# A recommender tower: the top network in 128-row chunks of paired 64-output matmuls, and one layer's sums on ScalarE

## The edit

The chunks become 128 rows each, eight of them: steps 0 to 2, and then two steps each; the last one holds steps 15 and 16. Each chunk has three pieces (layer 1, layer 2, last layer) in place of five. Each matmul of the top network is split into two of 64 outputs, one for each half of the output partitions, over 128 columns. In the last layer h2 is stationary and the one column of weights moves, so that the result stands as 128 partitions x 1 and is stored without a transposing pattern. The piece of layer 2 of the last chunk but one stands ahead of the last interaction layer, and its last layer before that layer's fourth group. ScalarE sums interaction layer 1, with an accumulating activation for each pair of rows, in every step but the last. The loads of the top network's weights are issued one or two steps earlier.

```diff
-CHUNKS = [(0, 5), (5, 9), (9, 13), (13, 16), (16, 17)]
+CHUNKS = [(0, 3)] + [(s, s + 2) for s in range(3, STEPS, 2)]
...
-FIRST_A, FIRST_B, SECOND_A, SECOND_B, THIRD = range(5)
+FIRST, SECOND, THIRD = range(3)
 PIECES = {}
 for c, (_, end) in enumerate(CHUNKS[:FINAL]):
-    for piece in (FIRST_A, FIRST_B, SECOND_A, SECOND_B, THIRD):
-        PIECES.setdefault(end + min(piece, CHUNKS[c + 1][1] - end - 1), []).append((c, piece))
+    for piece in (FIRST, SECOND, THIRD):
+        if end + piece < LAST:
+            PIECES.setdefault(end + piece, []).append((c, piece))
+PIECES[LAST] = [(FINAL - 1, SECOND), (FINAL - 1, THIRD)]
+
+GROUP_OF = {(FINAL - 1, THIRD): 3}
...
+        hidden1_ps = [x0g_ps[:, 0, CHUNK_B * j:CHUNK_B * (j + 1)] for j in range(H1_TILES)]
+        hidden2_ps = [x0g_ps[:, 1, CHUNK_B * j:CHUNK_B * (j + 1)] for j in range(H2_TILES)]
+        output_ps = x0g_ps[:, 1, CHUNK_B * H2_TILES:CHUNK_B * H2_TILES + 1]
...
                 layer(s, 2, x2_ps)
-                sums(s, 1)
+            sums(LAST, 1)
             sums(LAST, 2)
...
+            def sums1(s):
+
+                act.wait_ge(relu_done[1], s + 1)
+                for b in range(ROWS_OF[s] // 2):
+                    cols, at = slice(DIM * b, DIM * (b + 1)), FIRST_ROW[s] // 2 + b
+                    made = act.activation(spare[:, cols], relu[:, 1, cols], ACT.Copy, accum_out=z[:, 1, at:at + 1])
+                made.then_inc(act_summed1, 1)
...
-                act.activation(y_sb[:, 0:n], ps, ACT.Copy).then_inc(mlp_act, 1)
-                act.wait_ge(mlp_act, PIECES_OF_CHUNK * (c + 1))
-                act.dma_start(out[first:first + n, :].rearrange("b o -> o b"), y_sb[:, 0:n]).then_inc(stored, 16)
+                act.activation(y_sb[:], ps, ACT.Copy).then_inc(mlp_act, 1)
+                act.wait_ge(mlp_act, taken)
+                act.dma_start(out[first:first + n, :], y_sb[:]).then_inc(stored, 16)
...
             for s in range(STEPS):
-                for c, piece in PIECES.get(s, []):
-                    if piece == FIRST_A:
-                        mlp_input(c, range(3))
                 if s < LAST:
                     place_x0g(s + 1)
                     square(s + 1)
+                for c, piece in PIECES.get(s, []):
+                    if piece == FIRST:
+                        mlp_input(c, range(3))
                 finish(s, 1, x2_ps, x2_sb)
                 if s < LAST:
                     finish(s + 1, 0, x1_ps, x1_sb)
                 for c, piece in PIECES.get(s, []):
                     take(c, piece)
-                if s == LAST:
-                    mlp_input(FINAL, range(2))
+                if s < LAST:
+                    sums1(s)
+                else:
+                    mlp_input(FINAL, (2, 0, 1))
                 finish(s, 2)
             last_chunk()
...
+            def by_halves(ps, w, moving, first, final):
+
+                for h in range(2):
+                    made = pe.matmul(ps[MAPS * h:MAPS * (h + 1)], w[:, MAPS * h:MAPS * (h + 1)], moving, start=first,
+                                     stop=final)
+                return made
+
+            def third(ps):
+
+                for h in range(2):
+                    rows = slice(MAPS * h, MAPS * (h + 1))
+                    for k in range(H2_TILES):
+                        made = pe.matmul(ps[rows], h2[:, k, rows], wt3_sb[:, k:k + 1], start=k == 0,
+                                         stop=k == H2_TILES - 1)
+                return made
...
+                    for j in range(H1_TILES):
+                        out_f = slice(P * j, P * (j + 1))
+                        by_halves(hidden1_ps[j][:, 0:n], wt1a_sb[:, out_f], zt_a[:, 0:n], True, False)
+                        made = by_halves(hidden1_ps[j][:, 0:n], wt1b_sb[:, out_f], zt_b[:, first:first + n], False, True)
+                elif piece == SECOND:
...
+                    for j in range(H2_TILES):
+                        for k in range(H1_TILES):
+                            made = by_halves(hidden2_ps[j][:, 0:n], wt2_sb[:, k, P * j:P * (j + 1)], h1[:, k, 0:n],
+                                             k == 0, k == H1_TILES - 1)
...
-                    if piece == THIRD:
-                        between.setdefault(4, []).append((c, piece))
-                    elif piece in (SECOND_A, SECOND_B) and (c, FIRST_B) in PIECES[s]:
-                        between.setdefault(2, []).append((c, piece))
+                    if (c, piece) in GROUP_OF:
+                        between.setdefault(GROUP_OF[c, piece], []).append((c, piece))
                     else:
                         mlp(c, piece)
```

More of the change, by code:

```diff
@@ L105 @@
 LAST = STEPS - 1
-CHUNKS = [(0, 5), (5, 9), (9, 13), (13, 16), (16, 17)]
+CHUNKS = [(0, 3)] + [(s, s + 2) for s in range(3, STEPS, 2)]
 FINAL = len(CHUNKS) - 1
-FIRST_A, FIRST_B, SECOND_A, SECOND_B, THIRD = range(5)
+FIRST, SECOND, THIRD = range(3)
 PIECES = {}
 for c, (_, end) in enumerate(CHUNKS[:FINAL]):
-    for piece in (FIRST_A, FIRST_B, SECOND_A, SECOND_B, THIRD):
-        PIECES.setdefault(end + min(piece, CHUNKS[c + 1][1] - end - 1), []).append((c, piece))
+    for piece in (FIRST, SECOND, THIRD):
[3 more added lines that the diff above has]
+GROUP_OF = {(FINAL - 1, THIRD): 3}
+ORDER = [x for s in range(STEPS) for x in PIECES.get(s, [])]
 CHUNK_ROWS = [FIRST_ROW[end] - FIRST_ROW[a] for a, end in CHUNKS]
@@ L127, in inputs_after, with made_after, taken_after @@
 def inputs_after(c):
-    return sum(2 * 3 * len(runs(i)) for i in range(c + 1)) - (2 if c == FINAL else 0)
+    return sum(2 * 3 * len(runs(i)) for i in range(c + 1))
 H1_TILES, H2_TILES = HID1 // P, HID2 // P
-SIGNALS_OF_CHUNK = 5
-PIECES_OF_CHUNK = H1_TILES + H2_TILES + 1
+TAKEN = [H1_TILES, H2_TILES, 1]
+def made_after(c, piece):
+    return ORDER.index((c, piece)) + 1
+def taken_after(c, piece):
+    return sum(TAKEN[x[1]] for x in ORDER[:made_after(c, piece)])
+MADE, TAKEN_ALL = len(ORDER), sum(TAKEN[piece] for _, piece in ORDER)
 def taken_before(s):
-    return sum(2 if piece in (FIRST_A, FIRST_B) else 1 for i in range(s) for _, piece in PIECES.get(i, []))
+    return sum(TAKEN[piece] for i in range(s) for _, piece in PIECES.get(i, []))
 def summed2_after(s):
@@ L216, in cin_tower_kernel @@
         relu = sb("relu", [P, 3, HALF])
+        spare = sb("spare", [P, HALF])
         z = sb("z", [P, 3, BATCH // 2])
@@ L224, in cin_tower_kernel @@
         h2 = sb("h2", [P, H2_TILES, CHUNK_B])
-        y_sb = sb("y_sb", [1, CHUNK_B])
+        y_sb = sb("y_sb", [CHUNK_B, 1])
         wt3_sb = sb("wt3_sb", [P, HID2 // P])
@@ L243, in cin_tower_kernel @@
         mlp_in = sem("mlp_in")
+        wt2_in = sem("wt2_in")
         rows_done = sem("rows_done")
@@ L260, in cin_tower_kernel @@
         summed = [sem(f"summed{l}") for l in range(3)]
+        act_summed1 = sem("act_summed1")
         zt_ready = sem("zt_ready")
@@ L323, in _ @@
                 load_tiles(s)
-                for dst, src in {2: ((wt1a_sb[:], wt1_a),),
-                                 3: ((wt1b_sb[:], wt1_b), (wt3_sb[:], wt3), (bt1_sb[:], bt1), (bt2_sb[:], bt2)),
-                                 4: ((wt2_sb[:], wt2), (zt_b[MAPS:, :], dense_t))}.get(s, ()):
+                for dst, src in {1: ((wt1a_sb[:], wt1_a), (zt_b[MAPS:, :], dense_t)),
+                                 2: ((wt1b_sb[:], wt1_b), (wt3_sb[:], wt3), (bt1_sb[:], bt1), (bt2_sb[:], bt2))
+                                 }.get(s, ()):
                     sp.dma_start(dst, src).then_inc(mlp_in, 16)
+                if s == 3:
+                    sp.dma_start(wt2_sb[:], wt2).then_inc(wt2_in, 16)
             sp.wait_ge(stored, 16 * len(CHUNKS))
@@ L477, in finish @@
                     return
-                if s > 0 and l < 2:
-                    act.wait_ge(summed[l], s)
+                if s > 0 and l == 0:
+                    act.wait_ge(summed[0], s)
+                if s > 0 and l == 1:
+                    act.wait_ge(act_summed1, s)
                 act.activation(relu[:, l, 0:half(s)], ps[:, 0:half(s)], ACT.Relu).then_inc(relu_done[l], 1)
@@ L493, in mlp_input @@
                     if l == 2:
-                        act.wait_ge(relu_done[2], summed2_after(CHUNKS[c][1] - 1))
+                        act.wait_ge(relu_done[2], summed2_after(min(CHUNKS[c][1], LAST) - 1))
+                    elif l == 1:
+                        act.wait_ge(act_summed1, min(CHUNKS[c][1], LAST))
+                        if c == FINAL:
+                            act.wait_ge(summed[1], 1)
                     else:
@@ L497, in mlp_input @@
                     for a, end in runs(c):
+                        if l == 2:
+                            end = min(end, LAST)
                         rows = slice(FIRST_ROW[a], FIRST_ROW[end])
@@ L507, in hidden1, with output @@
             def hidden1(c, j, signal, ps):
-                act.wait_ge(mlp_mm, SIGNALS_OF_CHUNK * c + signal)
+                act.wait_ge(mlp_mm, signal)
```

(76 more changed lines are left out.)

## What the kernel has to compute

```python
# x0: 1024 rows x 32 fields x 16, gathered from 32 tables by ids
xk = x0
outs = []
for W in (W0, W1, W2):                       # 64 maps each
    xk = relu(einsum('bmd,bhd,mhk->bkd', x0, xk, W))
    outs.append(sum(xk, axis=2))             # over the 16 of an embedding
z = concatenate(outs, axis=1)                # 1024 x 192
h = concatenate([z, dense_ctx], axis=1)      # 1024 x 208
h = maximum(h @ W_top1 + b_top1, 0)          # 512 wide
h = maximum(h @ W_top2 + b_top2, 0)          # 256 wide
y = h @ W_top3                               # 1024 x 1
```

## Baseline

| | before |
|---|---|
| median time | 609.29 us |
| profiled execution, own time | 609.08 us |
| its span | 607.3 us |
| TensorE busy | 568.8 us (94%) |
| VectorE busy | 551.4 us (91%) |
| ScalarE busy | 309.7 us (51%) |
| GpSimd busy | 479.7 us (79%) |
| granted TensorE clock, mean | 0.997 |
| 34.5 us from 346.0: TensorE, VectorE, ScalarE busy | 34.50, 34.50, 19.52 us |

### One profiled run, no edit

The page is one execution under the profiler, slowest core; times in us unless marked ns, Lnnn a source line. Parts: engine busy times, 40 slices in busy tenths (PEclk is TensorE's granted clock), DMA queues, the critical chain, the costliest instruction groups (busy, mean ns, idle before and its releaser), DMA issues.

```text
span 607.3 us, 8084 instructions
## 1 busy us (share of the span) xinstructions
PE 568.8 (94%) x2710; PEld 205.5 (34%) x2710; DVE 551.4 (91%) x343; ACT 309.7 (51%) x1363; POOL 479.7 (79%) x363
## 2 busy tenths in 40 slices
PE   0789897999999999999999999999999999999997
PEld 0235422222233333333333333333333333343344
DVE  0289989999999999999999999999999999999490
ACT  0124726454546747454555747454555746453442
POOL 6777678869888888988889888888888898939360
PEclk9999999999999999999999999999999999999998
DMA  3696968776978767576777757677876757576000
GB/s 102 241 346 246 388 213 312 242 284 224 347 282 322 264 220 295 200 299 246 315 281 283 272 216 295 220 288 273 315 282 265 285 203 302 215 313 242 1 1 0
DMA packets 34788, 150.89 MB, mean 248 GB/s; under 512 B 7830, under 2 KB 15578, under 8 KB 18362
## 3 DMA queue, kind: packets, MB, share of 16 engines
q1 hardware_dynamic: 26544, 148.26, 63.2%
q0 software_dynamic: 8192, 2.11, 3.0%
q10 hardware_dynamic: 10, 0.00, 0.0%
HBM read 147.20 MB, written 3.15 MB: 248 GB/s over the span
## 4 chain that ended last, share of the span: by engine, by line
PE 49%; DVE 27%; DMA 12%; issue 8%; POOL 4%; SPq 1%; ACT 1%; DVEq 0%
PE y_ps L568 44%; DVE prod L386 25%; DMA x0bc<-x_rows 8%; POOL emb L342 3%; DMA emb<-table,row_sb 2%; PE x0g_ps L634 2%; DVE z L414 1%; DMA x_rows<-emb 1%; PE x0g_ps L628 1%; PE x0g_ps L639 1%; PE x0g_ps L629 1%; PE x0g_ps L657 0%; POOL pool_prod L356 0%; DMA off_sb<-id_offset 0%; SPq L289 0%
## 5 line engine op out<-in xcount | busy, mean ns | idle before, releaser
L386 DVE TENSOR_TENSOR prod<-x0bc,x_ps 128x2048 f32<-128x2048 f32 (+2 forms) x270 | 462.1, 1782 | 11.7 <-ACT x_ps L468 10.7
L568 PE MATMUL y_ps<-prod,w_sb 128*64 128x512 f32 (+1 forms) x1772 | 385.0, 567 | 11.5 <-DVE prod L386 10.9
L342 POOL DMA_INDIRECT emb<-table,row_sb x256 | 245.3, 958 | 66.1 <-issue 63.6
L356 POOL TENSOR_TENSOR pool_prod<-x0bc,x_sb 128x1024 f32<-128x1024 f32 (+1 forms) x101 | 233.4, 2318 | 42.5 <-ACT x_sb L485 32.7
L568 PEld LDWEIGHTS y_ps<-prod,w_sb 128*64 128x64 f32 x1772 | 123.0, 137 | 249.5 <-issue 203.0
L475 ACT ACTIVATE relu<-y_ps 128x16 f32<-128x16 f32 x480 | 79.6, 291 | 113.7 <-PE y_ps L568 113.7
L468 ACT ACTIVATE x_ps<-y_ps 64x512 f32<-64x512 f32 (+1 forms) x136 | 74.1, 545 | 99.2 <-PE y_ps L568 96.4
L568 PE MATMUL y_ps<-pool_prod,w_sb 128*64 128x512 f32 (+1 forms) x404 | 101.2, 581 | 0.0
L386 DVE TENSOR_TENSOR prod<-x0bc,x0g_ps 128x2048 f32<-128x2048 f32 (+1 forms) x34 | 72.2, 2157 | 21.4 <-DMA x0bc<-x_rows 16.8
L485 ACT ACTIVATE x_sb<-relu 64x512 f32<-64x512 f32 (+1 forms) x128 | 78.7, 615 | 3.4
L475 ACT ACTIVATION_READ_ACCUMULATOR relu<-y_ps 128x1 f32 x480 | 79.8, 318 | 0.1
(11 more groups left out here) (36 smaller groups left out, 79.7 us busy)
## 6 DMA issues: line engine op xcount, KB each, us to landing
x0bc<-x_rows SPq DMA_DIRECT2D x128, 1024.0 KB, 7.7
x0g<-x_rows SPq DMA_DIRECT2D x15, 512.0 KB
emb<-table,row_sb POOLq DMA_INDIRECT x256
x_rows<-emb SPq DMA_DIRECT2D x15, 128.0 KB, 1.7
x_rows<-emb SPq DMA_DIRECT2D x17, 64.0 KB, 1.9
w_sb<-w SPq DMA_DIRECT2D x2, 512.0 KB, 4.4
x0g<-x_rows SPq DMA_DIRECT2D x2, 256.0 KB
wt_sb<-wt SPq DMA_DIRECT2D x1, 512.0 KB, 4.9
```

What stands on the lines that cost most here:

```text
L342: pool.indirect_dma_start(emb[:, turn, DIM * n:DIM * (n + 1)], None, table, bass.IndirectOffsetOnAxis(row_sb[:, at:at + 1], 0)).then_inc(g ...
L356: pool.tensor_tensor(pool_prod[:, n % POOL_RING, 0:width(s)], x0bc[:, tile_columns(s, j)], x[:, 0:width(s)], ALU.mult).then_inc(pool_produ ...
L386: made = dve.tensor_tensor(out, left, right, ALU.mult)
L568: made = pe.matmul(ps[MAPS * h:MAPS * (h + 1), 0:half(s)], w, moving[:, half(s) * h:half(s) * (h + 1)], start=first, stop=final)
```

## On the chip

Change in run time: +1.1%.

The change makes the kernel slower: 617.75 us, the median of ten runs (611.83 to 621.48), against 609.32 us (608.47 to 612.37). The ratio is 1.0106, with a 95% interval of 1.007 to 1.0141; it leaves out the slowest execution, 621.48 us, as it lies over 1.5% above the fastest. The profiled execution took 613.38 us, so it is one of the shorter ones, and the trace shows less of the loss than the median holds.

A forecast was written before the change was run, and what follows sets the result against it. The prediction took VectorE's pace as the bound, with TensorE close behind, and subtracted 7 us for some 13 steps and 3 us at the end from 609.3, giving 599.3; it predicted 599.5 us, between 593.5 and 606.5.

The forecast's parts named there:

- The step of VectorE: Where the change acts, moving the layer 1 sum to ScalarE takes VectorE's 64-row step from 34.35 to about 33.76 us.
- 13 steps at 0.55 us: Some 13 steps, with VectorE and TensorE in a near tie, gain 0.55 us each: 7 us.
- carry 5 us more a step without harm: ScalarE gains some 5 us a step, 32 short sums; busy 19 us of 34.5, it should fit them in.
- 64-wide pairs over 128 columns: Top network on TensorE: two 64-wide matmuls side by side should keep the column rate, 1.85 us a step.
- a quarter of that network's layer 1: Top network on TensorE before the change: a piece taking 1.93 us was taken as a quarter of layer 1.
- sum of 33.9 us a step: TensorE before the change: 31.75 us of records a step, plus four 1.93 us pieces and one of 0.96 in four steps.
- The strongest counter-case: Short matmuls on TensorE pay a floor, 0.11 us a record: 3.9 us more on each step, 35.7 in all; about 622 us.
- Layer 2 out of the last interaction layer, and a shorter one in the final chunk: At the end, layer 2's 2.87 us move to earlier idle time and the final 2.65 may fall to 1.8: 3 us.
- the 10 us of the forecast's sum: Whole kernel: the gains subtracted from 609.3 us, 7 us from some 13 steps and 3 us at the end.

## Looking back

### Why the prediction was wrong

The forecast was 599.5 us and faster; it was 617.75 us and slower.

**The main cause.** With the rows stationary in the last layer a chunk's results stand in 128 partitions, and the store becomes 128 writes of four bytes to neighbouring addresses. This is the step that failed: the forecast has no term for the store at all, neither in its sum nor among its ways to a slower outcome, as if the new layout had no price. With that one part undone the kernel took 601.04 us, 16.7 us less than the changed one. With that part made alone on the kernel before, it took 621.08 us, 11.8 us more. With the same 128 packets at 512 bytes each, written to a scratch tensor, it took 600.21 us, so it is that the writes are small and side by side, and not their number; which of these two counts is not separated.

**How it costs time.** In two ways. The seven stores ahead of the last cost 13.6 us: without them, and so with most of the result unwritten, the kernel took 604.1 us. The two kept traces, of a short execution with these stores and a long one without, differ by 6.9 us (611.6 against 604.7), so where the rest goes is not shown. While one is under way the gathers of table rows take longer (13.0% of DMA time for 131 packets, against 3.4% for 192 in a stretch without a store), and the copies of x0, which wait for them, come up to 3.1 us after VectorE needs them. VectorE's idle time ahead of these products is 12.6 us from 150 us on, 4.2 us without the seven stores, and 0.9 us in the kernel before. The store at the end is issued 1.6 us sooner than before, at 604.19, but the span ends 7.4 us behind it, where one row of results took 1.5 us. The Trainium skill, in "DMA: Bandwidth & Descriptors", under Specifications, gives 512 B as the least transfer for full rate and says that below it the DMA engine does a read-modify-write. The runs agree that the small writes are the slow ones: four bytes cost 7.4 us at the end, 512 bytes 2.0 us. That it is a read-modify-write they do not show. The same page, under "Back-pressure in remote DMA", says of copies between cores that stalled writes stall the source engine's other queues too. The longest gather packet, 4.32 us against 1.39, looks like the same thing within one core, but no run here separates a stalled DMA engine from a busy memory.

**The step of VectorE.** With one of its sums gone, VectorE's step was to fall from 34.35 to about 33.76 us, and where nothing is late it does: 33.75 us, from 157.47 to 191.22. What that is worth was mis-sized: 13 steps at 0.55 us were put at 7 us, and the sums moved to ScalarE by themselves brought 2.9 us (606.46 us). Ten steps took 343.8 us in the kernel before, 340.9 us with the sums moved alone, and 341.4 us with all of the change but the column store, where TensorE's narrow matmuls are in too: 2.4 to 2.9 us of gain, not 5.5. The missing term is the arrival of x0bc, the copies of x0 that VectorE multiplies. Before the change VectorE's pace just covered it, with holes of 0.9 us in all after 150 us; with the sums moved alone they were 6.4 us. The trace of the kernel before had it: SyncE began to issue a step's loads of x0bc at 357.58, they land in 7.7 us (the page's median), which makes an estimate of 365.3, and VectorE's first product of them begins at 365.73. The forecast compared VectorE with TensorE alone. What holds the loads to their time, of the gathers, GpSimd's own products and TensorE behind them, no run separates.

**ScalarE.** It was expected to carry 5 us more a step without harm. It carries some 6.4 us more: from 250 to 525 us, eight steps, it is busy for 206.2 us with the sums moved alone and 154.6 us before. The size was low, but that kernel is faster than the one before, so the verdict "without harm" held.

**TensorE.** The step that 64-wide pairs over 128 columns keep the column rate was right: 3.73 us a chunk, where 3.7 were expected. A piece of the top network that took 1.93 us in the kernel before, which the forecast calls a quarter of that network's layer 1, is half of it (two of four tiles); its sum of 33.9 us a step for TensorE counts the pieces rightly and isn't touched. The strongest counter-case, a floor of 0.11 us a record for short matmuls, didn't come: layer 2's 32 records took 1.74 us, 0.054 us each. That case was to end near 622 us. The measured 617.75 us is not a sign of it; the slower time came by the store.

**The end.** Layer 2 out of the last interaction layer, and a shorter one in the final chunk, were to bring 3 us. The first product of that layer began 2.05 us later than before (579.87 against 577.82) and the last copy of results 1.6 us sooner (603.99 against 605.59), so that stretch gained 3.65 us. The store's 5.9 us (7.4 us from the last issue to the end, in place of 1.5) took it back and more. In the profiled executions that is the whole account: 2.05 - 3.65 + 5.9 = 4.3 us.

**What the change would be without the store.** With each chunk's results stored as one row, the rest of the change is worth 8.3 us (601.04 against 609.31). That this is near the 10 us of the forecast's sum is in part luck, as its largest term, 7 us, was well over twice too large: 2.9 from the sums, and some 5.4, the difference of two medians, from the chunks, the narrow pairs and the end.

### What to carry to other kernels

Before a result is turned so that its values lie one to a partition, read how its store will look: one value of four bytes in each packet can cost time that its byte count and its queue's share (0.1% here) don't show. Bring such values into one partition, or make each packet wide, even if TensorE or ScalarE then do slightly more; here the row form takes TensorE 0.53 us a chunk in place of 0.20, and ScalarE 0.27 in place of 0.17, and saves 16.7 us. And when the engine that sets the pace is made quicker, look next at the loads it meets, as their slack can be the limit of the gain.

### What the hardware showed that was not expected

The time of the last store was the same for 64 and for 128 values: 64 writes of four bytes ended the span 7.4 us after the issue, 128 writes also 7.4 us. Its packets had all been handed over within 0.2 us (605.03 to 605.23 in the packet records of the changed kernel), so nearly all of the time passes after that, with the DMA otherwise idle. What happens in that time is open.

One hole cost more than its length. TensorE stood idle for 1.93 us, up to 300.52, as VectorE had been idle ahead of 298.18, and the granted clock then fell to the lower of its two levels, 1.2 GHz. Busy time by stretch (start and end, length, TensorE, weight loads, VectorE, ScalarE, GpSimd, granted clock, DMA share, GB/s):

```profile
298.00:302.00 4.00, 2.07 (x12) 0.48 (x8) 3.52 (x2) 3.85 (x7) 3.00 (x4) 0.98 1.02 405
302.00:304.00 2.00, 1.79 (x6) 0.29 (x4) 2.00 (x3) 1.32 (x3) 1.50 (x2) 0.50 0.99 390
304.00:306.00 2.00, 2.00 (x10) 0.67 (x8) 2.00 (x3) 0.00 (x0) 1.86 (x2) 0.68 0.24 81
306.00:308.00 2.00, 2.00 (x36) 1.83 (x34) 2.00 (x1) 1.77 (x4) 1.98 (x2) 1.00 0.44 127
```

A group of eight records took 3.00 us there and 1.94 us in other steps. The equally long hole ahead of 439.71 left the clock at full speed (1.00 from 436 to 446), so not every hole pays this. How much of the spread of the runs comes from it is not measured.
